# One table of PSUM banks for all uses, and a new order of steps, in a cross attention kernel on eight cores

### What is the reference?

```python
q = _heads(hidden_states @ to_q_w)
h_txt = _sdpa(q, _heads(ehs_txt @ to_k_w), _heads(ehs_txt @ to_v_w))                 # 77 rows
h_obj = _sdpa(q, _heads(ehs_obj @ to_k_object_w), _heads(ehs_obj @ to_v_object_w))   # 4 rows
h_oth = _sdpa(q, _heads(ehs_oth @ to_k_others_w), _heads(ehs_oth @ to_v_others_w))   # 4 rows
h_ip = _sdpa(q, _heads(ehs_ip @ to_k_ip_w), _heads(ehs_ip @ to_v_ip_w))              # 35 rows
out = _merge(h_txt) + _merge(h_obj) + _merge(h_oth) + _merge(h_ip)
return out @ to_out_w + to_out_b + hidden_states
```

### What does the change do?

Two things.

First, all eight banks are one tensor `banks`. A table for each kind of step gives each single use its bank, or for the maxima its two neighbouring banks. `holders` goes through PE's order once and notes for each use which use had each of its banks last; `banks_free` waits for that one's reader. So a scores step can stand on a bank that a reciprocals step had, and waits then for DVE and not for ACT. The number of banks that a kind of step has at one time is no longer fixed.

Second, all tables of numbers are others, so that the steps of all engines stand in another order. The steps and their instructions are the same. One semaphore is new: the stacked keys of batch 3 count on `k_fourth`, as they are now issued partly ahead of those of batches 1 and 2.

```diff
-LD_X = ((35,), (102,), (296,), (337,), (535,), (684,), (751,), (1001,))
+LD_X = ((18,), (37,), (136,), (308,), (403,), (577,), (645,), (960,))
...
+SCORE_BANK = (
+    ((0,), (1,), (2,), (0,), (2,), (6,), (7,), (3,), (0,), (2,)), ((3,), (2,), (6,), (0,), (3,), (2,), (0,), (3,), (2,), (0,)),
...
+def in_order(**tables):
     order = sorted((t, name, b, x) for name, times in tables.items() for b, row in enumerate(times) for x, t in enumerate(row))
-    order = [(name, b, x) for _, name, b, x in order]
-    return {use: (i % 2, order[i - 2] if i >= 2 else (None, 0, 0)) for i, use in enumerate(order)}
+    return [(name, b, x) for _, name, b, x in order]
+
+
+def holders(order, banks):
+
+    latest, before = {}, {}
+    for use in order:
+        name, b, x = use
+        mine = banks[name][b][x]
+        before[use] = []
+        for bank in mine:
+            if bank in latest and (latest[bank], bank) not in before[use]:
+                before[use].append((latest[bank], bank))
+            latest[bank] = use
+    return before
...
-        a_ps = ps("a_ps", [P, 2, 512], F32)
-        b_ps = ps("b_ps", [P, 2, 512], F32)
-        r_ps = ps("r_ps", [P, 2, 512], F32)
-        t_ps = ps("t_ps", [P, 2, 512], F32)
+        banks = ctx.enter_context(nc.psum_tensor("banks", [P, 8, 512], F32))
...
-                if a > 0 or b > 0:
-                    pe.wait_ge(max_done, 5 * b + a)
-                for bank, (half, g) in enumerate(A_BANKS[a]):
+                banks_free("maxima", b, a)
+                for at, (half, g) in enumerate(A_BANKS[a]):
...
-                if n >= 2:
-                    pe.wait_ge(exp_done, n - 1)
+                banks_free("scores", b, u)
...
-                if n >= 2:
-                    pe.wait_ge(p_done, n - 1)
+                banks_free("spread", b, u)
```

More of the change, by code:

```diff
@@ new lines @@
+LD_WK = ((0, 5, 10, 18),)
+LD_WK_IP = ((23,),)
+LD_WQ = ((14,),)
+LD_OBJ = ((65,),)
+LD_IP = ((30,),)
+LD_SMALL = ((61,),)
+LD_ORDER = ((148,),)
+LD_OTH = ((74,),)
+LD_LATE = ((55,),)
+LD_IDENT = ((160,),)
+LD_DEN = ((614,),)
+LD_BCAST = ((194,),)
+LD_HALVES = ((167,),)
+LD_SHIFT = ((602, 154),)
+LD_WV = ((49,),)
+LD_WV_IP = ((248,),)
+LD_WV_OBJ = ((595,),)
+LD_WV_OTH = ((521,),)
+LD_WO = ((68,),)
+LD_BIAS = ((682,),)
+LD_X = ((18,), (37,), (136,), (308,), (403,), (577,), (645,), (960,))
+V_STORE = ((283, 434, 440, 453, 633, 639, 664, 703, 709),)
@@ new lines @@
+HI_WK = ((32, 72, 76, 120),)
+HI_TXT = ((58, 61, 69, 150),)
+LO_WK = ((67, 78, 133, 167),)
+LO_TXT = ((63, 71, 87, 171),)
+FIRST_AT = ((72, 109, 164, 177),)
+HI_WQ = ((111,),)
+LO_WQ = ((122,),)
+HI_IP = ((161,),)
+LO_IP = ((175,),)
+HI_WIP = ((138,),)
+LO_WIP = ((152,),)
+HI_LATE = ((241,),)
+LO_LATE = ((282,),)
+HI_WV = ((200,),)
+LO_WV = ((212,),)
+HI_WVIP = ((399,),)
+LO_WVIP = ((412,),)
+HI_WO = ((276,),)
+LO_WO = ((426,),)
+MIX_WO = ((719,),)
+K_HIGH = ((197, 211, 217, 256, 269, 289, 336, 364, 414, 479),)
@@ L391, in k_bank @@
             if t < KT_IP:
-                return (a_ps[:, 0, :], a_ps[:, 1, :], b_ps[:, 0, :])[t]
-            if t == KT_IP:
-                return b_ps[:, 1, :]
+                return bank("first", 0, 0, t)
+            if t < KT_SMALL:
+                return bank("ip", 0, t - KT_IP)
             if t == KT_SMALL:
-                return a_ps[:, 0, :]
-            return r_ps[:, r_turn[("ip", 0, t - KT_IP - 1) if t < KT_SMALL else ("late", 0, t - KT_LATE)][0], :]
+                return bank("order", 0, 0)
+            return bank("late", 0, t - KT_LATE)
         def k_shape(tensor, t):
@@ L646, in small_keys @@
                     pe.wait_ge(load_in[n], 16)
-                t_bank_free("small", 0, 0)
-                bank = t_bank("small", 0, 0)
+                banks_free("small", 0, 0)
+                out = bank("small", 0, 0)
                 for k in range(KC // 2):
@@ L654, in small_keys @@
                             deep = KC // 2 * half + k
-                            last = nc.tensor.matmul(bank[at:at + SMALL, 0:SLOTS * HD], small_tok[:, deep, row:row + SMALL], land[:, deep, :],
+                            last = nc.tensor.matmul(out[at:at + SMALL, 0:SLOTS * HD], small_tok[:, deep, row:row + SMALL], land[:, deep, :],
                                                     start=(k == 0), stop=(k == KC // 2 - 1), tile_position=(0, at), skip_group_check=True)
@@ L669, in values @@
                 s, at, n = VTILES[v]
-                r_bank_free("value", v)
-                out = r_ps[:, r_turn["value", 0, v][0], :]
+                banks_free("value", 0, v)
+                out = bank("value", 0, v)
                 if s == SMALLS:
@@ L757, in scores @@
                     pe.wait_ge(m_in[i], 16 * (b // R + 1))
-                if n >= 2:
-                    pe.wait_ge(exp_done, n - 1)
+                banks_free("scores", b, u)
                 for h in range(2):
-                    last = nc.tensor.matmul(pair(b_ps, n)[:, h, :], key_slot(b, 2 * u + h), q_stack[:, i, 2 * u + h, :], start=True, stop=True)
+                    last = nc.tensor.matmul(pair("scores", b, u)[:, h, :], key_slot(b, 2 * u + h), q_stack[:, i, 2 * u + h, :], start=True, stop=True)
                 last.then_inc(b_done, 1)
@@ L767, in denominators @@
                 pe.wait_ge(exp_done, PAIRS * (b + 1))
[L768 to L769 removed]
+                banks_free("sums", b, 0)
+                out = bank("sums", b, 0)
                 for n in range(HEADS):
                     g, j = divmod(n, 4)
[L772 removed]
+                    last = nc.tensor.matmul(out[32 * j:32 * j + 32, 0:S], den_sb[:, g, :], p_head(b, n),
                                             start=(g == 0), stop=(g == G - 1), tile_position=(0, 32 * j), skip_group_check=True)
@@ L914, in exponentials @@
                     act.wait_ge(v_done, 3 * before + min(pair_of // 4, 2) + 1)
-                nc.scalar.activation(p_pair(n), pair(b_ps, n), ACT.Exp, scale=SCALE).then_inc(exp_done, 1)
+                nc.scalar.activation(p_pair(n), pair("scores", b, u), ACT.Exp, scale=SCALE).then_inc(exp_done, 1)
             def copy_den(b, _):
```

346 lines of the change are left out of this document (167 added, 179 removed), and 42 rows, old and new, of tables (EXPS, MAX_BANK, NORMALISE, NORMS).

### What did one profiled run look like?

One profiled execution on the slowest core, in us unless ns is written; L12 is line 12 of the kernel. 1 busy time (PEld: TensorE's weight loads), 2 busy tenths in 40 slices (PEclk: granted clock), 3 DMA queues, 4 the chain that ended last, 5 costly groups with the idle time before them and its releaser, 6 DMA issues.

```text
span 221.4 us, 5098 instructions; the slowest of 8 cores (213.4 to 221.4 us)
## 1 busy us (share of the span) xinstructions
PE 191.3 (86%) x1906; PEld 149.6 (68%) x1906; DVE 145.7 (66%) x263; ACT 125.3 (57%) x301; POOL 112.1 (51%) x166
## 2 busy tenths in 40 slices
PE   0387899999967769899689999999999999989994
PEld 0377889999756545678365976976777657646553
DVE  1627551457644466469847997998886974859752
ACT  3339666860455384686932795577692856631230
POOL 0006899891476214367691367448281534445342
PEclk9999999999987695999979999999999999999999
DMA  6799579786659759469925448653823250402103
GB/s 148 228 299 349 174 197 249 149 252 189 185 141 306 203 146 232 106 177 203 184 55 150 134 128 179 146 193 81 196 95 86 83 150 3 141 18 96 59 4 118
DMA packets 26625, 34.48 MB, mean 156 GB/s; under 512 B 3416, under 2 KB 22608, under 8 KB 26576
## 3 DMA queue, kind: packets, MB, share of 16 engines
q1 hardware_dynamic: 25592, 31.57, 54.5%
q10 hardware_dynamic: 1008, 2.58, 3.7%
HBM read 15.55 MB, written 3.85 MB: 88 GB/s over the span
## 4 chain that ended last, share of the span: by engine, by line
PE 57%; DMA 12%; DVE 11%; issue 5%; ACT 5%; SPq 5%; POOL 2%; ACTq 1%; DVEq 0%; POOLq 0%
PE t_ps L801 8%; PE r_ps L788 8%; PE t_ps L772 7%; PE r_ps L613 7%; PE a_ps L735 5%; DMA q_stack<-q_part 5%; DMA wip_land<-in_wk 5%; PE b_ps L761 5%; DVE p_sb L1035 3%; PE t_ps L814 3%; DVE m_sb L1021 3%; PE t_ps L817 3%; PE t_ps L705 2%; SPq L521 2%; PE t_ps L709 2%
## 5 line engine op out<-in xcount | busy, mean ns | idle before, releaser
L1021 DVE TENSOR_REDUCE m_sb<-a_ps 128x8 f32<-128x616 f32 x80 | 46.0, 616 | 25.9 <-PE a_ps L735 25.7
L1035 DVE TENSOR_TENSOR p_sb<-r_ps,p_sb 120x512 f32<-120x512 f32 x80 | 51.7, 680 | 10.0 <-PE r_ps L788 9.7
L915 ACT ACTIVATE p_sb<-b_ps 120x512 f32<-120x512 f32 x80 | 45.6, 599 | 11.8 <-PE b_ps L761 11.3
L761 PE MATMUL b_ps<-q_stack,k_stack 108*120 108x256 bf16 x160 | 30.2, 285 | 4.4 <-ACT p_sb L915 2.6
L788 PE MATMUL r_ps<-inv_stack,bcast_sb 96*120 96x256 bf16 x160 | 30.7, 287 | 1.8 <-DVE p_sb L1035 1.6
L1111 POOL TENSOR_TENSOR att_lo<-t_raw,att_hi 128x256 fp32r<-128x256 f32 x24 | 17.5, 730 | 26.1 <-ACT t_raw L945 26.1
L735 PE MATMUL a_ps<-k_stack,q_stack 96*128 96x120 bf16 x320 | 24.7, 223 | 2.9 <-issue 1.7
L788 PEld LDWEIGHTS r_ps<-inv_stack,bcast_sb 96*120 96x120 bf16 x160 | 17.4, 135 | 13.2 <-DVE p_sb L1035 8.6
L1067 POOL TENSOR_TENSOR q_rest<-q_rest,q_part 112x256 f32<-112x256 f32 x24 | 18.0, 757 | 14.7 <-ACT q_rest L881 14.5
L761 PEld LDWEIGHTS b_ps<-q_stack,k_stack 108*120 108x120 bf16 x160 | 18.1, 137 | 10.5 <-ACT p_sb L915 5.6
L735 PEld LDWEIGHTS a_ps<-k_stack,q_stack 96*128 96x128 bf16 x320 | 20.0, 102 | 6.3 <-issue 3.8
(11 more groups left out here) (122 smaller groups left out, 403.8 us busy)
## 6 DMA issues: line engine op xcount, KB each, us to landing
q_stack<-q_part SPq DMA_DIRECT2D x48, 168.0 KB, 3.8
xres<-in_x SPq DMA_DIRECT2D x8, 320.0 KB, 3.5
out<-xres SPq DMA_DIRECT2D x8, 320.0 KB, 2.2
x_sb<-in_x_t SPq DMA_DIRECT2D x8, 256.0 KB, 4.1
k_stack<-k_blk SPq DMA_DIRECT2D x24, 78.8 KB, 3.1
k_stack<-k_blk SPq DMA_DIRECT2D x12, 157.5 KB, 4.4
inv_stack<-inv_part SPq DMA_DIRECT2D x24, 64.0 KB, 2.2
q_stack<-m_t SPq DMA_DIRECT2D x8, 126.0 KB
```

The lines of the kernel that those rows point to most:

```text
L761: last = nc.tensor.matmul(pair(b_ps, n)[:, h, :], key_slot(b, 2 * u + h), q_stack[:, i, 2 * u + h, :], start=True, stop=True)
L915: nc.scalar.activation(p_pair(n), pair(b_ps, n), ACT.Exp, scale=SCALE).then_inc(exp_done, 1)
L1021: nc.vector.tensor_reduce(dst(first, first + 1), src[:, :, :, at:at + n], AX.X, ALU.max)
L1035: nc.vector.tensor_tensor(p_pair(n), pair(r_ps, n), p_pair(n), ALU.mult).then_inc(p_done, 1)
```

### How fast was the old version?

| | us |
|---|---|
| median of 3 runs | 222.5 |
| the runs | 222.29, 222.50, 236.34 |
| span of the profiled execution, slowest core | 221.4 |
| spans of the 8 cores in it | 213.4 to 221.4 |
| PE busy | 191.3 (86%) |
| DVE, ACT, POOL busy | 145.7, 125.3, 112.1 |

### Faster or slower?

Faster: a run takes 4.0% less time than it did.

The changed kernel takes 212.52 us (median, 211.61 to 213.22), the kernel before 222.39 us on the same chip: ratio 0.960, interval 0.954 to 0.966. Some executions of any of these kernels are a few per cent longer at a lower clock (such as the 236.34 us above), and ratios compare the others alone, so that a ratio need not be the quotient of the two medians. The forecast was 212.3 us.

The account below looks back on a forecast made before the run. PE, busy 86% of the span, was taken as the bound, so only its waits count. Terms 2.9 + 2.1 + 3.4 + 1.4 + 0 + 1.4 - 1.0 = 10.2 us made 222.5 into 212.3 us; range 206.5 to 219.5.

Parts of the forecast that it names:

- Bank waits, 60 to 120 us: PE's bank waits of 4.1 us in this stretch go, less a new 1.2 us wait: gain 2.9 us.
- forecast hole of 1.2 us: PE would stand 1.2 us before batch 0's denominators, waiting for the last exponentials, in the old wait's place.
- The load of batch 4's x: Its DMA goes out earlier in SP's queue, so PE's 2.1 us wait for it goes: gain 2.1 us.
- Bank waits, 120 to 193 us: Weight loads' 5.9 us and matmuls' 1.0 us of bank waits shrink: gain 3.4 us, bounds 1.0 and 5.9.
- The end: From 193 us DVE is the limit; PE running ahead gains only DVE's idle time, 1.4 us.
- Waits for DMAs: PE's 4.4 us for batch 4's keys and queries, small values' weights and maxima's rows stay: gain 0.
- The clock: PE's slow clock from 64 to 70 us goes with the wait before it, others stay: gain 1.4 us.
- New waits: Scores may stand on a bank that DVE holds and delay PE's queue: 1.0 us lost, bounds 0 and 5.1.
- SP's queue as the pace of the middle: Rival, 0.19: SP's DMA issuing sets batch 4's first maxima step, 6.4 us of gains are lost: 218.7 us.
- The late DMAs going too: Rival, 0.10: the 4.4 us that PE waits for late DMAs go as well: 207.9 us.
- The bursts: Rival, 0.09: PE stands ahead of each batch's denominators and the clock falls at all eight: 226 us.
- the 208.6 us that I worked out from the rule: With every bank wait gone, the two bank terms would be 4.1 and 5.9 us, giving 208.6 us.

Follow-up runs that it names:

- banks_longest: The kernel before with its step order kept, each PSUM use taking whichever of the eight banks has been free the longest: 219.56 us, ratio 0.992.
- max_one_pair: The changed kernel's order with the maxima on banks 0 and 1 alone and all other uses on the other six: 252.9 us, ratio 1.149.

### Why the prediction came out right in sum, and where it did not

The prediction was right in kind about the second half and about the load of x. That the sum is hit to 0.2 us is luck: it gave too much to the part up to 116 us and too little to the rest, by some 3 us each.

*Bank waits, 60 to 120 us: forecast -2.9 us.* Failed. "In rows 3 they are 2.3 + 1.0 + 0.5 + 0.3 = 4.1 us", and I let 2.9 of them go. Bank waits of PE are now 2.2 + 1.6 + 1.2 = 5.0 us, before maxima steps only: more work in flight meets the same readers. The forecast hole of 1.2 us ahead of batch 0's denominators is there in size (the 1.2 us for `p_sb`, at 86.55 us, 1.5 us before the denominators), but on a maxima step that wants a bank of the scores. On the other cores nearly the same waits stand.

*The load of batch 4's x: -2.1 us.* The wait is gone, as forecast. That putting the load back costs 2.8 us is no proof of the term's size, since PE then stands at another step. And 2.1 us was core 5's share: on the other cores this wait was 0.3 to 3.5 us.

*Bank waits, 120 to 193 us: -3.4 us, bounds 1.0 and 5.9.* Right in kind, too small: the rest between the denominators of batches 2 and 7 falls by 4.7 us, to 0.9. The clock is 1.00 in this part in both kernels (in the one before it is low up to 116.7 us, ahead of it), so all of it is waiting. The weight loads' waits for banks went from 5.9 to 1.8 us, under the 2 us that the prediction named as the sign, and what they cost was nearer to their whole length than to the middle. But "banks by need" was not the cause by itself, as banks_longest shows: with the old order it gave 1.1 us here.

*The end: -1.4 us, bound 1.4.* Mis-sized, outside its bound: the rest behind batch 7's denominators falls by 3.6 us. I read DVE's idle time from 203 us on. DVE's waits for spreads, before from 190 us and after from 182 us:

```profile
DVE p_sb L1035 <- PE r_ps L788: 4.1, 4, 2.8
```

```profile
DVE p_sb L1085 <- PE banks L838: 0.4, 1, 0.4
```

The one of 2.8 us lay ahead of my window. The chain behind the last product is as long as it was, as forecast.

*Waits for DMAs: 0.* About right in sum by chance, 4.4 us before and 3.3 + 0.5 us now, but not the same ones: keys of batch 4 and the maxima's rows no longer hold PE up, the queries of batch 2 do.

*The clock: -1.4 us.* Failed in sum. It held where it was worked out (64 to 70 us is at 1.00, without the wait before it). From 60 to 120 us the loss is 0.11 x 30 + 0.16 x 22 = 6.8 us against 0.23 x 30 + 0.21 x 8 = 8.6; but the start, at 1.00 before, now loses 0.07 x 51 = 3.6 us. So the clock costs 1.8 us more where 1.4 less was forecast. The slow stretches from 18 and from 70 us follow waits of 4.5 and 3.3 us; that behind 90 us follows no such wait. The mean granted clock of the slowest core fell, from 0.961 to 0.951, and that of all eight from 0.979 to 0.968.

*New waits: +1.0 us.* The term meant waits for banks. The largest new ones are for data, at places that it left out: the queries of batch 2 (3.3 us), and the start, where the order of the first 25 us was changed as well. That costs 4.5 us of waiting and the slow clock behind it; as waits of the old kernel are gone from the same part, the rest up to the first denominators grows by only 0.8 us. All together the start and the middle gave 3.3 - 0.8 = 2.5 us, where the terms gave over 5; from 116 us on it was 4.7 + 3.6 = 8.3 us where they gave 4.8. The two errors nearly cancel.

*The rivals.* SP's queue as the pace of the middle: wrong as put, since batch 4's first maxima step, at 110.24 us on core 6, waits for nothing; yet one step of it was true, that DMAs hold the middle up, and there it is their landing and not SP. The late DMAs going too: two of three did, a new one came. The bursts: PEclk is 1.00 from 120 to 193 us, through five sets of denominators. So the case of the Trainium skill, "TensorE: Matmul & The Clock Gate", section "A second HAM failure mode: psum-queue depth-cycling", is not this kernel's. It is nearer in max_one_pair, where PE waits for a pair 20 times and PEclk is 0.77 and 0.89 from 60 to 180 us. The rule of the Trainium skill, "Perfetto Trace Analysis", section "Matmul Optimizations", that all eight banks be in use, is borne out by the dose: 213, 231 and 250 us with eight, seven and six banks. But the old order had all eight in use too, and gained 0 to 1.8 us by a free choice; the 208.6 us that I worked out from the rule would have needed every bank wait to go, and 5.0 us of them stand between 60 and 120 us.

### What carries over to other kernels?

A free choice of buffers and the order of steps are one change: the choice alone gave 0 to 1.8 us of 9.9, and the order can't run without it. With the old fixed pairs its steps would wait in a circle. Before you price such a change by today's waits for a buffer, ask what the step would wait for next; and when a wait names a buffer's reader, look at what that reader itself was waiting for. Cut both programs at the same steps and compare the stretches, on all cores: sums of listed waits missed the start and the end here, and one wait, for the same DMA, was 0.5 us on one core and 4.5 on another.

### What was not expected of the hardware?

One bank less than the order was laid out for cost 18 us of 212. Some 12 of them are waits that PE's rows show; with a single pair for the maxima the waits grow by 20 us, and the granted clock falls from 0.951 to 0.898 besides. From batch 2 to batch 7 the eight cores of the kernel before take the same time to 0.03 us (76.73 to 76.76 us), though they start on it up to 8 us apart. And stacked keys landed 2.2 us after their issue before a transfer of 640 KB went out on the same queue, and 5.4 us after it; that the one is the cause of the other was not tested.
